# Loads of the heads in 1 KB rows, late weights through SyncE, and turns inside the up projection of a transformer tower

## The diff under test

There are four parts. The loads of a step: instead of six transfers, some of which repeat a part in several slots, in rows of 4 KB (four heads together), there are twelve, one for each slot of queries and of keys, with rows of 1 KB; the scratch tensor and the weights return to the plain order of channels. The later weights (`more`) are issued by SyncE behind the last load of the stage instead of by ScalarE in step 1. ScalarE computes one unused square root before it waits for the last sums of the first attention. In the up projection the turns of the next batch, and ScalarE's copies of them, stand in the middle of a batch's matmuls instead of ahead of them and behind its evacuations.

```diff
--- before.py
+++ after.py
@@ -398,7 +398,7 @@
     tri = sparse or causal
     row, col = attention_slots(sparse, tri)
     last_rows = max(u for key, u in row.items() if key[0] == "max")
-    scratch = nc.dram_tensor(f"{name}_scratch", [B, 3, 2, NG, D, GH, T], BF16, kind="Internal").ap()
+    scratch = nc.dram_tensor(f"{name}_scratch", [B, 3, 2, C, T], BF16, kind="Internal").ap()
     twice = pre == "affine"
     sems = ["var", "sd", "sd2", "v2", "dve", "pre", "hb", "hsd", "hm", "hall", "wq", "wb", "xn", "hi", "mid", "lo", "wr0", "wr1", "wr2", "wr3", "ld0", "ld1", "ld2", "ld3",
             "zero", "sel", "pool", "ks", "st", "ex", "sc", "mx", "nmd", "rp", "vs", "ov", "of", "msk", "g"]
@@ -413,7 +413,7 @@
     if twice:
         bufs += [("var2", NT, F32), ("rsv2", NT, F32)]
     if then is not None:
-        bufs += [("hstt", NT * 6, F32), ("top", NT, F32), ("bottom", NT, F32), ("most", 1, F32)]
+        bufs += [("hstt", NT * 6, F32), ("top", NT, F32), ("bottom", NT, F32), ("most", 1, F32), ("warm", 1, F32)]
     if sparse:
         bufs += [("maskb", 2 * TPB * T, BF16), ("maskt", 2 * TPB * T, BF16), ("ksr", T, F32), ("kcol", TPB, F32),
                  ("junk", P, F32), ("eq", T, F32), ("gb", TPB * T, BF16)]
@@ -475,26 +475,24 @@
             if load_here:
                 w.load(sp)
 
+            slots = [(0, 0), (0, 1), (1, 0), (0, 2), (2, 0), (1, 1)]
+
             def load(x):
-
                 if x.g == 0:
                     for i in range(4):
                         sp.wait_ge(wr[i], 48 * (x.b + 1))
-                for dst, q in ((qs, 0), (ks, 1)):
-                    for slot, first, count in ((0, 0, 3), (3, 1 - q, 2), (5, 2 * (1 - q), 1)):
-                        to = dst[x.g][D * slot:D * (slot + count), :]
-                        part = scratch[x.b, first:first + 1, q, x.g] if q == 0 else scratch[x.b, first:first + count, q, x.g]
-                        part = part.rearrange("m d h n -> m d (h n)")
-                        if q == 0:
-                            part = part.to_broadcast([count, D, GH * T])
-                        sp.dma_start(to, part).then_inc(ld[x.g], 16)
+                for slot, (a_, b_) in enumerate(slots):
+                    for dst, q, m in ((qs, 0, a_), (ks, 1, b_)):
+                        part = scratch[x.b, m, q, x.g * GH * D:(x.g + 1) * GH * D]
+                        sp.dma_start(copy_rows(dst[x.g][D * slot:D * slot + D, :], T),
+                                     part.rearrange("(h d) n -> d h n", d=D)).then_inc(ld[x.g], 16)
 
             def store(b, m):
                 u = 4 * b + m
                 for n, buf, sem in ((0, hi, s["hi"]), (1, mid, s["mid"]), (2, lo, s["lo"])):
                     sp.wait_ge(sem, u + 1)
-                    to = scratch[b, n, m // 2, 2 * (m % 2):2 * (m % 2) + 2].rearrange("g d h n -> (g d h) n")
-                    sp.dma_start(to, buf[u % 4]).then_inc(wr[u % 4], 16)
+                    sp.dma_start(scratch[b, n, m // 2, m % 2 * P:(m % 2 + 1) * P, :], buf[u % 4]
+                                 ).then_inc(wr[u % 4], 16)
 
             for m in range(4):
                 store(0, m)
@@ -515,6 +513,8 @@
                 if x_.g == 3 and x_.b + 2 < B:
                     for m in range(1, 4):
                         store(x_.b + 2, m)
+                if n + 4 == CORE_STEPS and more is not None:
+                    more.load(sp)
 
         @s.block.tensor
         def _(pe):
@@ -731,7 +731,7 @@
                 x, t = step((TPB * n + kt + LEAD) // TPB), (kt + LEAD) % TPB
                 if x is not None:
                     if t == 0 and j == 0:
-                        pe.wait_ge(ld[x.g], 96 * (x.b + 1))
+                        pe.wait_ge(ld[x.g], 192 * x.b + 192)
                     rows(x, t, j)
 
             x_transposes(0, 0)
@@ -1221,8 +1221,6 @@
             rows_out(Step(0))
             for n in range(CORE_STEPS):
                 before, x_, after = step(n - 1), Step(n), step(n + 1)
-                if n == 1 and more is not None:
-                    more.load(act)
                 for kt in range(TPB):
                     if 4 * n + kt >= 2:
 
@@ -1246,8 +1244,8 @@
             sums_out(Step(CORE_STEPS - 1))
             att_copy(B - 1, 1)
             if then is not None:
-                for b in range(B):
-                    act.wait_ge(s["hb"], b + 1)
+                nc.scalar.activation(s["warm"][:, :], c.eps[:, 0:1], ACT.Sqrt)
+                act.wait_ge(s["hb"], B)
                 nc.scalar.activation(s["hstt"][:, 0:NT], then.mv[:, :].rearrange("p (t s) -> p t s", s=2)[:, :, 1], ACT.Sqrt,
                                      bias=c.eps[:, 0:1]).then_inc(s["hsd"], 1)
 
@@ -1560,13 +1558,18 @@
 
                 @s.block.scalar
                 def _(act):
-                    for b in range(B):
+                    def turned(b):
                         for a in range(2):
                             act.wait_ge(s["tr"], 2 * b + a + 1)
                             nc.scalar.copy(copy_rows(xf[b % 2], T)[:, :, a * 256:(a + 1) * 256],
                                            copy_rows(s.ps[:, a, :], 256)).then_inc(s["xf"], 1)
+
+                    turned(0)
+                    for b in range(B):
                         for m in range(2 * FT):
                             n = 2 * FT * b + m
+                            if m == FT + 3 and b + 1 < B:
+                                turned(b + 1)
                             act.wait_ge(s["gu"], n + 1)
                             at = slice((m // 2) * N + b * T, (m // 2) * N + (b + 1) * T)
                             if m % 2 == 0:
@@ -1591,11 +1594,11 @@
                             last.then_inc(s["tr"], 1)
                     turn(0)
                     for b in range(B):
-                        if b + 1 < B:
-                            turn(b + 1)
                         pe.wait_ge(s["xf"], 2 * b + 2)
                         for m in range(2 * FT):
                             n = 2 * FT * b + m
+                            if m == FT and b + 1 < B:
+                                turn(b + 1)
                             if n >= 6:
                                 pe.wait_ge(s["ev"], n - 5)
                             wt = (w.gate, w.up)[m % 2]
@@ -3485,21 +3488,17 @@
-    by_dim = _np.arange(C).reshape(NG, GH, D).transpose(0, 2, 1).reshape(-1)
-
-    def qk(wq, wk):
-        return _np.concatenate([wq[..., by_dim], wk[..., by_dim]], -1)
     a = "L0_attn_"
-    lay["a0_wqk"] = qk(g[a + "Wq"].T, g[a + "Wk"].T)
+    lay["a0_wqk"] = _np.concatenate([g[a + "Wq"].T, g[a + "Wk"].T], 1)
...
```

More of the change, by code:

```diff
@@ L3487, in column @@
         return _np.concatenate([v.reshape(-1, P).T for v in vs], 1)
-    by_dim = _np.arange(C).reshape(NG, GH, D).transpose(0, 2, 1).reshape(-1)
-    def qk(wq, wk):
-        return _np.concatenate([wq[..., by_dim], wk[..., by_dim]], -1)
     a = "L0_attn_"
-    lay["a0_wqk"] = qk(g[a + "Wq"].T, g[a + "Wk"].T)
+    lay["a0_wqk"] = _np.concatenate([g[a + "Wq"].T, g[a + "Wk"].T], 1)
     lay["a0_wv"], lay["a0_wo"] = g[a + "Wv"].T, g[a + "Wo"].T
-    lay["a0_bqk"] = column(qk(g[a + "bq"], g[a + "bk"]))
+    lay["a0_bqk"] = column(g[a + "bq"], g[a + "bk"])
     lay["a0_bv"], lay["a0_bo"] = g[a + "bv"][None], g[a + "bo"][None]
@@ L3499 @@
     a = "L1_attn_"
-    lay["a1_wqk"] = qk(g[a + "wq"], g[a + "wk"])
+    lay["a1_wqk"] = _np.concatenate([g[a + "wq"], g[a + "wk"]], 1)
     lay["a1_wv"], lay["a1_wo"] = g[a + "wv"], g[a + "wo"]
-    lay["a1_bqk"] = column(qk(g[a + "bq"], g[a + "bk"]))
+    lay["a1_bqk"] = column(g[a + "bq"], g[a + "bk"])
     lay["a1_bv"], lay["a1_bo"] = g[a + "bv"][None], g[a + "bo"][None]
@@ L3517 @@
     a = "L3_attn_"
-    lay["a3_wqk"], lay["a3_wv"] = qk(g[a + "qkv_w"][:, :C], g[a + "qkv_w"][:, C:2 * C]), g[a + "qkv_w"][:, 2 * C:]
-    lay["a3_bqk"], lay["a3_bv"] = column(qk(g[a + "qkv_b"][:C], g[a + "qkv_b"][C:2 * C])), g[a + "qkv_b"][None, 2 * C:]
+    lay["a3_wqk"], lay["a3_wv"] = g[a + "qkv_w"][:, :2 * C], g[a + "qkv_w"][:, 2 * C:]
+    lay["a3_bqk"], lay["a3_bv"] = column(g[a + "qkv_b"][:2 * C]), g[a + "qkv_b"][None, 2 * C:]
     lay["a3_wo"], lay["a3_bo"] = g[a + "out_w"], g[a + "out_b"][None]
```

## What the kernel has to compute

```python
# attention (first layer: only 64 keys chosen by key_scores; third: causal)
q = (x @ wq + bq).reshape(B, S, H, Hd).transpose(0, 2, 1, 3)
k = (x @ wk + bk).reshape(B, S, H, Hd).transpose(0, 2, 1, 3)
v = (x @ wv + bv).reshape(B, S, H, Hd).transpose(0, 2, 1, 3)
scores = jnp.einsum('bhqd,bhkd->bhqk', q, k) / math.sqrt(Hd)
attn = jax.nn.softmax(scores, axis=-1)
out = jnp.einsum('bhqk,bhkd->bhqd', attn, v)

# quantised feed-forward
x = act_qdq(x)                               # round to 16-bit integers, one scale
up = act_qdq(x @ lpbq_dequant(w_up).T)
gate = act_qdq(x @ lpbq_dequant(w_gate).T)
sig = fixed_qdq_u16(jax.nn.sigmoid(gate))
gate = act_qdq(gate * sig)
o = act_qdq(gate * up)
return o @ lpbq_dequant(w_down).T
```

## Where the time went without the edit

| quantity | value |
|---|---|
| time, median of 3 runs | 2301.85 us (2299.6 to 2309.74) |
| time of the profiled execution | 2302.82 us |
| its span in the trace | 2301.1 us |
| mean granted TensorE clock | 0.908 of full speed |
| TensorE (PE) busy | 1851.4 us, 80% |
| VectorE (DVE) busy | 1468.9 us, 64% |
| ScalarE (ACT) busy | 857.6 us, 37% |
| GpSimd (POOL) busy | 276.4 us, 12% |
| DMA packets | 54012, 84.97 MB |

### Profiler output for the unedited kernel

The page is one execution under the profiler, slowest core; times in us unless marked ns, Lnnn a source line. Parts: engine busy times, 40 slices in busy tenths (PEclk is TensorE's granted clock), DMA queues, the critical chain, the costliest instruction groups (busy, mean ns, idle before and its releaser), DMA issues. The chain is left out here.

```text
span 2301.1 us, 24366 instructions
## 1 busy us (share of the span) xinstructions
PE 1851.4 (80%) x8480; PEld 1020.7 (44%) x8548; DVE 1468.9 (64%) x2778; ACT 857.6 (37%) x1516; POOL 276.4 (12%) x354
## 2 busy tenths in 40 slices
PE   7689999681388899948999978668855899899798
PEld 6434445330352333324445645436632454444365
DVE  5477776435857677558876374478853676479814
ACT  1245545245525566611211123311132556532232
POOL 2002112000001112111000000000001445200100
PEclk9889999796697999969999989979986999899899
DMA  6122210000014221000000010000014221000000
GB/s 210 40 85 72 69 47 21 1 0 0 9 59 153 74 72 53 15 0 0 1 0 1 1 55 0 0 19 1 1 48 122 72 79 58 1 1 0 1 10 28
DMA packets 54012, 84.97 MB, mean 37 GB/s; under 512 B 6517, under 2 KB 39811, under 8 KB 53636
## 3 DMA queue, kind: packets, MB, share of 16 engines
q1 hardware_dynamic: 49872, 76.59, 10.1%
q10 hardware_dynamic: 4020, 6.84, 1.0%
HBM read 62.44 MB, written 20.97 MB: 36 GB/s over the span
## 5 line engine op out<-in xcount | busy, mean ns | idle before, releaser
L1235 ACT ACTIVATE a_pt<-a_ps 128x512 f32<-128x512 f32 (+1 forms) x608 | 327.9, 579 | 300.6 <-PE a_ps L661 144.9
L966 DVE TENSOR_REDUCE a_nmf<-a_ps 128x2 f32<-128x1024 f32 (+2 forms) x224 | 253.9, 1146 | 130.6 <-PE a_ps L647 74.8
L644 PE MATMUL a_ps<-a_ks_,a_qs 96*128 96x512 bf16 (+3 forms) x768 | 258.9, 350 | 67.8 <-DMA a_ks_<-a_scratch 28.2
L661 PE MATMUL a_ps<-a_qs,a_ks_ 128*128 128x512 bf16 (+3 forms) x711 | 231.2, 332 | 20.3 <-ACT a_pt L1235 17.2
L2036 PE MATMUL m_r_ps<-m_wq,m_r_xfb 128*128 128x512 f32 x384 | 179.5, 614 | 5.5 <-DVE m_r_prod L2373 5.5
L682 PE MATMUL a_ps<-a_pt,a_vsb 128*32 128x512 f32 (+3 forms) x1536 | 165.7, 504 | 7.4 <-POOL a_pt L1292 4.4
L661 PEld LDWEIGHTS a_ps<-a_qs,a_ks_ 128*128 128x128 bf16 x768 | 75.6, 99 | 198.8 <-ACT a_pt L1235 100.7
L1285 POOL COPY a_qs<-a_mrow 32x2048 bf16<-32x2048 bf16 x48 | 91.5, 1907 | 558.9 <-ACT a_mrow L1171 558.8
L956 DVE CUSTOM_DVE_ANT_0 a_ps<-a_ps,a_maskb 128x128 f32<-128x128 f32 (+3 forms) x256 | 118.8, 520 | 37.2 <-PE a_ps L644 28.6
L644 PEld LDWEIGHTS a_ps<-a_ks_,a_qs 96*128 96x128 bf16 x768 | 76.1, 101 | 142.3 <-DVE a_nmf L966 38.9
L3061 PE MATMUL i_s_ps<-i_s_xfb,i_wx 128*128 128x512 f32 x256 | 116.2, 597 | 0.0
(11 more groups left out here) (476 smaller groups left out, 3514.5 us busy)
## 6 DMA issues: line engine op xcount, KB each, us to landing
a_qs<-a_scratch SPq DMA_DIRECT2D x48, 192.0 KB
a_ks_<-a_scratch SPq DMA_DIRECT2D x48, 192.0 KB
a_scratch<-a_hib SPq DMA_DIRECT2D x48, 128.0 KB, 2.2
a_scratch<-a_midb SPq DMA_DIRECT2D x48, 128.0 KB, 2.2
a_scratch<-a_lob SPq DMA_DIRECT2D x48, 128.0 KB, 3.5
a_qs<-a_scratch SPq DMA_DIRECT2D x48, 128.0 KB
a_ks_<-a_scratch SPq DMA_DIRECT2D x48, 128.0 KB
tok_x1b<-in_xT SPq DMA_DIRECT2D x2, 2048.0 KB, 9.3
```

The lines of the kernel that those rows point to most:

```text
L644: mm = nc.tensor.matmul(s.ps[:, bank, o:o + W], qs[x.g][0:R, j * T + t * P:j * T + (t + 1) * P], ks[x.g][0:R, j * T:j * T + W], start=True ...
L661: mm = nc.tensor.matmul(s.ps[:, bank, o:o + W], ks[x.g][:, j * T + kt * P:j * T + (kt + 1) * P], qs[x.g][:, j * T + q0:(j + 1) * T], start ...
L966: nc.vector.tensor_reduce(nm[x.par][:, first:first + n_], scores, AX.X, ALU.max).then_inc(s["mx"], 1)
L1235: nc.scalar.activation(to, copy_rows(s.ps[:, bank, 0:heads * (T - q0)], T - q0), ACT.Exp).then_inc(s["ex"], 1)
```

## On the chip

Change in run time: -2.7%.

The changed kernel takes 2240.94 us (median of 4 runs, 2238.05 to 2244.15); the kernel before, run beside it, 2301.62 us. The ratio is 0.973, with a 95% interval of 0.9703 to 0.9757: 60.7 us faster. The profiled execution took 2240.26 us, its span is 2238.4 us, and the mean granted clock of TensorE is 0.917 (0.908 before).

A forecast was written before the change was run, and what follows sets the result against it. TensorE, working in order, was taken to be held up at a few places by other engines or loads. The terms -16 - 2 - 14 - 1 + 5 = -28 us gave 2273 us, range 2256 to 2293 us.

The forecast's parts named there:

- the stall in the third attention: Third attention: ScalarE's 12.62 us weight issue leaves TensorE still for 16.6 us; issuing from SyncE instead gains about 16 us.
- the up projection: Up projection before the second attention: turns in mid-batch remove TensorE's waits for integers and copies, about -14 us.
- the early square root: First attention's end: the early square root hides a table load of 1.28 us, counted as -1 us.
- the weights in the second attention: Second attention: the later weights' issues are short, so moving them off ScalarE counts only -2 us.
- the loads: Starts of second and third attention: twelve issues instead of six lose 2 to 5 us each, +5 us in all, or nothing.
- The fear of a slower kernel: Third attention: twelve transfers at some 1.2 us each fill a step, TensorE waits every step, near 2320 us; slower 0.06.

## Afterwards

### Why the forecast of 2273 us was wrong

The measured time is 2240.94 us, 32 us below the forecast and below its range of 2256 to 2293 us. The direction was right. Of the five terms, the stall in the third attention, the up projection and the early square root came out near their size; the weights in the second attention were under-sized, and the loads had the wrong sign.

**The main cause of the outcome.** Before the change a step's head loads were six transfers, four of them with three or two copies of 16 rows in the outermost place. Such transfers kept only 2 to 3 of the 16 DMA engines busy; the new ones, 16 rows outermost, keep 7.6 busy, and a step's load takes some 6 us instead of 14 us. The old loads put back alone cost 18.4 us. The weights put back on ScalarE alone cost 3.4 us, which is within the spread. Both put back cost 41.3 us: a further 19.5 us arise only where narrow head loads and the weights are in flight together. The loads and the weights together were forecast as a gain of 13 us and are worth 41.3 us.

The turns put back alone cost 10.5 us in the median and 16.6 us at the end of their stage, and the hidden table load is worth 1.3 us. By the profiled executions this accounts for nearly all: the kernel with old loads and early weights is 44.2 us longer than the changed one and 18.5 us shorter than the one before, and 17.3 us of these 18.5 us lie where the turns and the table load are, so 61.5 of the 62.7 us between the two are placed.

That the outermost size and not the length of the rows makes the difference is shown by the kernel with twelve transfers in rows of 4 KB, which took 2229.84 us, no slower than the changed one; the kernel with six transfers in rows of the same length took 2259.35 us. More transfers alone do not do it: 24 transfers with copies outermost kept 2.8 engines busy. Six transfers with 16 rows outermost were not tried. By the Trainium skill, "DMA: Bandwidth & Descriptors", section "Why a DMA increments its semaphore by 16 and not by 1", a transfer goes to the largest number of engines up to 16 that divides the slowest dimension of both sides. By that rule the old transfers had three, two and 16 engines and the new ones have 16. The traces agree: 2.2 to 2.9 engines busy with rows of 4 KB and 2.8 with rows of 1 KB where copies stood outermost, against 6.1 and 7.6 with 16 rows outermost.

**The loads, forecast as a loss of 5 us: wrong in sign.** This is the step that failed. The sum took twelve issues instead of six for a cost at the starts of two stages, so it had the number of transfers and not their shape as what sets how long a load takes. A better spread over the engines came in only as an aside, credited to shorter rows and worth no more than taking the cost to nothing. Measured from the kernel with both parts undone, the new loads gained 37.9 us beside the early weights and, beside the late ones, 18.4 us. The profile had the better reading: a DMA share of 0.14 to 0.18 while a step's load was under way, and of 0.23 from 680 to 688 us at the start of the second attention, where TensorE then waited 6.8 us for the load. With so low a share the bytes are not the limit. Nor do twelve issues cost twice as much: they take 0.43 us each instead of 0.63 us, 5.2 us a step instead of 3.8 us. From the first issue of the second attention's loads to TensorE's first scores 13.9 us went by before (680.33 to 694.18) and 8.4 us after. The start of the second attention gained 5.8 us. At the start of the third TensorE's waits for head loads fell from 12.4 to 3.7 us, but how much of that is gained stays open: from the last step of the second attention to the first of the third it takes 778.5 us before and 774.1 us after, yet also 774.5 us with both parts undone and 11.3 us of such waits.

**The weights in the second attention, forecast as 2 us: 8.4 us.** The mechanism was incomplete. Only the issue time of ScalarE was counted. Behind four megabytes of weights the head loads, on few engines, also came late: TensorE waited 5.0 us for them, the clock in that stretch fell to 0.82, and step 2 to 3 took 21.98 us instead of 14.56 us. With either part alone put back the step takes 14.6 us, with both 20.97 us.

**The stall in the third attention, forecast as 16 us: about 21 us, and only half understood.** ScalarE's issue of 12.62 us did hold TensorE for 16.6 us, and moving the weights does remove it: with the old loads in place, steps 0 to 2 take 47.8 us with the weights on ScalarE and 27.1 us without. What the forecast did not have is why the issue was so long. With the wide head loads the same issue by ScalarE, at the same place and with the same weights, took 4.38 us; beside the narrow ones put back it took 12.11 us. With the new loads and the weights still on ScalarE steps 0 to 2 take 35.2 us: the loads alone remove over half of this term, so the two terms could not be added. That the issue waited for single engines which the narrow loads kept full is an inference, since the records do not name the engine of a packet. Steps 0 to 2 gained 21.6 us in all, some of it at the clock that TensorE got back after the stall (0.5 at the end of it), and the stage gained nothing net behind them.

**The up projection, forecast as 14 us: right.** The stage gained 15.9 us in the trace (of which the whole program kept 10.5 us in the median when only the turns were put back): the two waits of 4.71 us and the one of 2.14 us are gone, the first batch no longer waits for the second one's turn, and the turns themselves take 1.04 us instead of 1.97 us, as TensorE no longer stands idle ahead of them and its granted clock is 1.00 there (430 to 504 us), where it was 0.90 around the second turn before (440 to 457 us).

**The early square root, forecast as 1 us: right.** The table load of 1.28 us now lies under the last output's matmuls.

**The fear of a slower kernel, in which twelve transfers at some 1.2 us each fill a step of the third attention: not seen here,** where twelve issues take 5.2 us. It is what happened with 24 transfers of several copies: issues of 14.9 us a step, 82 us of waits for head loads, 2324.75 us.

### What to carry to other kernels

Look at the DMA share in a stretch in which an engine waits for a load: a share of one or two tenths with transfers under way can mean that they run on a few DMA engines, and here the fix was the shape (a dimension of 16 outermost on both sides, no leading dimension of two or three copies), even at the price of twice as many transfers. Check the queue too: 24 issues of 0.62 us filled a step by themselves. Such narrow transfers also harm others: beside them a small issue behind 2.5 MB of weights took 12.1 us instead of 4.4 us. So two parts of a change can each remove the same loss: price them singly and together. Put the work that prepares the next batch in the middle of the current one, where both its producer and its consumer have slack.

### What the runs showed of the hardware

- An issue of a head load by SyncE takes 0.42 to 0.43 us at the median where all have 16 rows outermost, and 0.62 to 0.63 us where two of three have copies outermost, with rows of 1 KB as with rows of 4 KB.
- Splitting a load into twice as many transfers made it faster: in the second attention the first scores start 8.4 us behind the first issue instead of 13.9 us.
- Beside wide head loads ScalarE's issue of a transfer of 1 KB behind 2.5 MB of weights took 4.38 us, beside narrow ones 12.11 and 12.62 us; SyncE, behind the last head load of the stage, took 1.25 us for it.
- A shift of one stage changed others that had not been touched: with the turns put back the profiled execution was 16.6 us late after their stage and 3.4 us late at its end, 13 us won again in stages that are the same in both kernels. Differences under some 10 us between two kernels that differ early are not to be put down to their stages without a look at the granted clock.
